# Layer-3 edge attributes gathered in an earlier stage into resident columns, inverse roots moved to ScalarE

**Profiler page.** The page is one execution under the profiler, slowest core; times in us unless marked ns, Lnnn a source line. Parts: engine busy times, 40 slices in busy tenths (PEclk is TensorE's granted clock), DMA queues, the critical chain, the costliest instruction groups (busy, mean ns, idle before and its releaser), DMA issues. The chain is left out here.

```text
span 5399.0 us, 116506 instructions
## 1 busy us (share of the span) xinstructions
PE 4005.7 (74%) x29310; PEld 3537.5 (66%) x29310; DVE 4300.8 (80%) x13362; ACT 2793.8 (52%) x8236; POOL 3115.4 (58%) x2653
## 2 busy tenths in 40 slices
PE   4765888888888888877878755676788477775776
PEld 4664667677777776766677754666787466674665
DVE  6886999999999999987776648999533387776998
ACT  5775555555555555548975535666322133334666
POOL 1112888888888888860025546666455477773232
PEclk8786898888888888889998976656777588777899
DMA  7997111111111111106643336777444233335555
GB/s 204 204 201 154 34 39 31 38 32 38 31 35 35 35 35 35 24 9 204 224 129 63 64 42 226 244 243 244 84 56 54 33 42 43 43 39 158 195 194 174
DMA packets 671979, 541.37 MB, mean 100 GB/s; under 512 B 355764, under 2 KB 526076, under 8 KB 671406
## 3 DMA queue, kind: packets, MB, share of 16 engines
q1 hardware_dynamic: 585630, 463.38, 30.8%
q0 software_dynamic: 86032, 73.97, 9.5%
HBM read 291.83 MB, written 245.21 MB: 99 GB/s over the span
## 5 line engine op out<-in xcount | busy, mean ns | idle before, releaser
L309 ACT ACTIVATE d_H<-d_X,d_shift,d_rstd 128x96 f32<-128x96 f32 (+2 forms) x2352 | 905.4, 463 | 526.3 <-DVE d_shift L304 524.7
L490 PE MATMUL d_psV<-K,d_H 128*96 128x128 f32 (+1 forms) x1568 | 308.7, 330 | 605.4 <-ACT d_H L309 604.1
L699 POOL DMA_INDIRECT e_X<-x,e_index x392 | 440.9, 1125 | 492.3 <-DMA e_index<-idx 366.3
L1652 ACT COPY e_OT<-e_psZ 128x512 f32<-128x512 f32 (+1 forms) x980 | 535.1, 582 | 244.1 <-PE e_psZ L1764 235.5
L1872 DVE TENSOR_TENSOR e_prod<-e_T,e_ak 128x2048 f32<-128x2048 f32 x294 | 654.4, 2281 | 4.7 <-issue 4.4
L1895 DVE TENSOR_REDUCE e_R<-e_prod 128x32 f32<-128x2048 f32 x294 | 653.1, 2278 | 0.0
L490 PEld LDWEIGHTS d_psV<-K,d_H 128*96 128x96 f32 (+1 forms) x1568 | 186.6, 147 | 689.2 <-ACT d_H L309 548.6
L1630 POOL TENSOR_TENSOR e_outer_v<-e_ak 128x1024 f32<-128x1024 f32 x294 | 607.8, 2467 | 0.7 <-PE e_psZ L1764 0.7
L1607 POOL TENSOR_TENSOR e_outer_p<-e_XA 128x1024 f32<-128x1024 f32 x294 | 570.0, 1967 | 7.4 <-PE e_psZ L1764 5.6
L250 DVE BATCH_NORM_STATS2 d_bn<-d_X 128x6 f32<-128x160 f32 (+1 forms) x1568 | 414.9, 313 | 145.1 <-POOL d_X L562 64.0
L1777 PE MATMUL e_psU<-e_OT,W 128*64 128x128 f32 x7840 | 457.9, 277 | 0.5 <-ACT e_OT L1652 0.5
(11 more groups left out here) (233 smaller groups left out, 11322.6 us busy)
## 6 DMA issues: line engine op xcount, KB each, us to landing
d_X<-x SPq DMA_DIRECT2D x388, 320.0 KB, 6.3
x<-d_Y SPq DMA_DIRECT2D x194, 320.0 KB, 7.9
p<-d_Y SPq DMA_DIRECT2D x97, 384.0 KB
d_Pt<-p SPq DMA_DIRECT2D x97, 384.0 KB
t<-e_zero SPq DMA_DIRECT2D x97, 320.0 KB
d_T<-t SPq DMA_DIRECT2D x97, 320.0 KB
out<-d_Y SPq DMA_DIRECT2D x97, 320.0 KB
e_EQ<-same SPq DMA_DIRECT2D x388, 64.0 KB
```

What stands on the lines that cost most here:

```text
L309: return nc.scalar.activation(out_ap, in_ap, ACT.Relu, bias=self.shift[0:n, b, q:q + 1], scale=self.rstd[0:n, b, q:q + 1])
L490: nc.tensor.transpose(psV[0:96, b % 2, q * n:(q + 1) * n], H[0:n, b, q // 2, at:at + 96], ident[0:n, 0:n])
L699: return pool.indirect_dma_start(out=out_ap, out_offset=None, in_=tab, in_offset=bass.IndirectOffsetOnAxis(ap=index, axis=0))
L1652: nc.scalar.copy(OT[:, t.slot % 2, h, :, 0:n], psZ[:, (h + 1) % 2, :].rearrange("p (c q) -> p c q", c=4)[:, :, 0:n]).then_inc(q["half_out" ...
```

**Starting point.**

| what | value |
| --- | --- |
| time, median of 3 | 5410.95 us (5404.62 to 5413.91) |
| the profiled execution, time | 5400.72 us |
| its span | 5399.0 us |
| busy: TensorE, VectorE, ScalarE, GpSimd | 4005.7, 4300.8, 2793.8, 3115.4 us |
| mean granted TensorE clock | 0.819 |
| from 2440 to 2700 us | layer 1, dense stage |
| from 4400 to 4800 us | layer 3, edges, steady part |

**Task.**

```python
h = jnp.maximum(_layernorm(x, axis=-1), 0.0)
x = x + layer0(h, ...); h = relu(layernorm(x)); x = x + layer1(h, ...)   # the same for layer 2
h = jnp.maximum(_layernorm(x, axis=-1), 0.0)
x = x + layer3(h, node_vec1, node_vec1_n2, node_vec1_n3, edge_attr_4, edge_attr_10, src, dst)
# layer 3; attributes a = node_vec1, c = node_vec1_n2, m = node_vec1_n3, one number per node
x1 = (h * a) @ W_l1_a + (h * c) @ W_l1_c                    # scalar and vector parts apart
weight = silu(edge_attr_10 @ W_fc1) @ W_fc2                 # 192 per edge
gs, gv = x1s[src], x1v[src]
mid0a, mid0b = w0 * gs * e_s, w3 * einsum('euc,ec->eu', gv, e_v) / SQRT3
mid1a, mid1b = w1 * gs * e_v, w2 * gv * e_s
agg = segment_sum([mid0a, mid0b, mid1a, mid1b], dst) / 4
m_ = (agg * a) @ W_l2_a + (agg * c) @ W_l2_c
out = sin(pi/8) * ((h * a) @ W_sc_a + (h * c) @ W_sc_c) + cos(pi/8) * (m_ * m) @ W_l3
```

**Patch.**

`ATT` holds the attributes of sources and targets of all edges. They are gathered by 196 indirect DMAs on GpSimd during the dense stage of layer 1 (`kind == 1`), by indices that stay resident in `IX`. `IX` and the vectors `EV` are loaded in layer 0 in portions, by SyncE, one portion in each of the first steps. In layer 3 the gathers of `NA` and `ND` are gone: VectorE copies two columns per tile out of `AA`, built once at the start of the stage. The Newton steps on VectorE are replaced by a square root on ScalarE, issued for two tiles in every second step, and a reciprocal on VectorE. The pipeline becomes two steps deeper, and `uniq` is loaded two steps ahead of its use instead of five.

```diff
         EV = outer.enter_context(nc.sbuf_tensor("EV", [P, tiles, 3], F32))
+        IX = outer.enter_context(nc.sbuf_tensor("IX", [P, 2, tiles, 2], I32))
+        ATT = outer.enter_context(nc.sbuf_tensor("ATT", [P, 2, tiles, 3], F32))
         ident = K[:, K_IDENT:K_IDENT + P]
         lower = K[:, K_LOWER:K_LOWER + P]
         junk = K[:, K_JUNK:K_JUNK + 1]
...
                 pair_used = sem(f"{tag}_pair_used")
+                if kind == 1:
+                    att_set, att_in = sem("att_set"), sem("att_in")
                 if kind >= 2:
...
                                 nc.gpsimd.tensor_tensor(early[0:n, b % 2, :, 0:n], eq[0:n, b, :, 0:n],
                                                         repeat(lower[0:n, 0:n], 1, 2), ALU.mult).then_inc(ix["masked"], 1)
                         sweep(pool, groups, full_groups, last_parts, STORE, step)
+
+                if kind == 1:
+                    @block.gpsimd
+                    def _(pool):
+                        nc.gpsimd.memset(ATT[:, :, :, :], 0.0).then_inc(att_set, 1)
+                        pool.wait_ge(att_set, 1)
+                        for k in range(tiles):
+                            n = P if k < full_tiles else last_edges
+                            for a in (SRC, DST):
+                                pool.indirect_dma_start(out=ATT[0:n, a, k, :], out_offset=None, in_=nattr,
+                                                        in_offset=bass.IndirectOffsetOnAxis(ap=IX[0:n, a, k, a:a + 1], axis=0)).then_inc(att_in, 16)
+                        pool.wait_ge(att_in, 32 * tiles)
 
                 if kind >= 2:
...
             with nc.cleanup_on_exit(), ExitStack() as ph:
                 tag = "e3"
 
-                GATHER, STATS, MAP, TURN, T_OUT, MIX, MIX_OUT, HID_OUT, FILTER, F_OUT, Z_AT, SUM, Z_OUT, LINEAR, RESULT, ADD = \
-                    1, 3, 4, 5, 6, 7, 8, 9, 10, 11, 12, 13, 14, 15, 16, 17
+                GATHER, STATS, ROOT, SCALES, MAP, TURN, T_OUT, MIX, MIX_OUT, HID_OUT, FILTER, F_OUT, Z_AT, SUM, Z_OUT, LINEAR, RESULT, ADD = \
+                    1, 3, 4, 5, 6, 7, 8, 9, 10, 11, 12, 13, 14, 15, 16, 17, 18, 19
 
                 def sb(name, shape, dt=F32):
                     return ph.enter_context(nc.sbuf_tensor(f"{tag}_{name}", shape, dt))
 
                 def pb(name, shape):
                     return ph.enter_context(nc.psum_tensor(f"{tag}_{name}", shape, F32))
-                e = EdgePhase(ph, tag, x3, SRC, DST, t3, D, (EA4, EA16), (FILTER - 2, SUM - 2, ADD - 5, ADD))
+                e = EdgePhase(ph, tag, x3, SRC, DST, t3, D, (EA4, EA16), (FILTER - 2, SUM - 2, ADD - 2, ADD))
                 norm = Norm(ph, tag, 1)
-                NA, ND, AM = sb("NA", [P, NB, 3]), sb("ND", [P, NB, 3]), sb("AM", [P, NB, 2])
-                na_in, nd_in, el_in = ring_sems(f"{tag}_na_in"), ring_sems(f"{tag}_nd_in"), ring_sems(f"{tag}_el_in")
+                NA, AM, AA = sb("NA", [P, NB, 2]), sb("AM", [P, NB, 2]), sb("AA", [P, tiles, 4])
+                el_in, attributes, na = ring_sems(f"{tag}_el_in"), sem(f"{tag}_attributes"), sem(f"{tag}_na")
...
 
                 @block.sync
                 def _(sp):
-                    def index_used(sp, t):
-                        if positive(t.turn):
-                            sp.wait_ge(e.rows_in[t.slot], t.turn * 16)
-                        if positive(t.turn):
-                            sp.wait_ge(na_in[t.slot], t.turn * 16)
-
-                    def step(tile):
-                        e.loads(sp, tile, index_used, (q["z_ready"], q["dot"]), q["z_turned"])
+                    def step(tile):
+                        e.loads(sp, tile, rows_used(e), (q["z_ready"], q["dot"]), q["z_turned"])
                         t = tile(TURN - 2)
...
                         t = tile(ADD)
                         if t:
                             e.add_rows(pool, t, q["result"])
-                        t = tile(STATS)
-                        if t:
-                            n, b = t.rows, t.slot
-
-                            if positive(t.n - (NB - 1)):
-                                pool.wait_ge(q["mix_out"], t.n - (NB - 1))
-                            pool.sem_inc(e.passed, 1)
-                            gather(pool, NA[0:n, b, :], nattr, e.index[0:n, b, SRC:SRC + 1]).then_inc(na_in[b], 16)
-                        t = tile(Z_OUT)
-                        if t:
-                            n, b = t.rows, t.slot
-
-                            pool.wait_ge(e.uniq_in[t.slot], (t.turn + 1) * 16)
-                            if positive(t.n - (NB - 1)):
-                                pool.wait_ge(q["am"], t.n - (NB - 1))
-                            pool.sem_inc(e.passed, 1)
-                            gather(pool, ND[0:n, b, :], nattr, e.uniq[0:n, b, DST:DST + 1]).then_inc(nd_in[b], 16)
                     sweep(pool, tiles, full_tiles, last_edges, ADD, step)
...
                     dve.wait_ge(pad_zeroed, 1)
                     nc.vector.tensor_copy(FCR1[0:10, :], w("fcr1")).then_inc(padded, 1)
                     nc.vector.tensor_copy(L1S[S:P, :], w("l1_s")).then_inc(padded, 1)
-
-                    def root_steps(t, *steps):
-
-                        if t:
-                            for at in steps:
-                                norm.newton(dve, t, at)
+                    nc.vector.tensor_copy(AA[:, :, 0:2], ATT[:, 0, :, 0:2]).then_inc(attributes, 1)
+                    nc.vector.tensor_tensor(AA[:, :, 2:4], ATT[:, 1, :, 0:2], repeat(ATT[:, 1, :, 2], 2, 2), ALU.mult).then_inc(attributes, 1)
+                    dve.wait_ge(attributes, 2)
+
+                    def attr(t):
+                        return AA[0:t.rows, bass.ds(t.n, 1), :].rearrange("p a c -> p (a c)")
 
                     def step(tile):
                         tn, tr, tx, th, tf, tz = tile(STATS), tile(RESULT), tile(MIX_OUT), tile(HID_OUT), tile(FILTER), tile(Z_AT)
...
                             norm.statistics(dve, tn, [e.X[0:tn.rows, tn.slot, 0, :]])
                         if tr:
                             n, b = tr.rows, tr.slot
-                            dve.wait_ge(nd_in[tr.slot], (tr.turn + 1) * 16)
                             if positive(tr.n - (NB - 1)):
                                 dve.wait_ge(q["result"], tr.n - (NB - 1))
-                            nc.vector.tensor_scalar(AM[0:n, b, :], ND[0:n, b, 0:2], ND[0:n, b, 2:3], None, ALU.mult)\
-                                .then_inc(q["am"], 1)
+                            nc.vector.tensor_copy(AM[0:n, b, :], attr(tr)[:, 2:4]).then_inc(q["am"], 1)
+                        tq = tile(MIX)
+                        if tq:
+                            n, b = tq.rows, tq.slot
+                            if positive(tq.n - (NB - 1)):
+                                dve.wait_ge(q["mix_out"], tq.n - (NB - 1))
+                            nc.vector.tensor_copy(NA[0:n, b, :], attr(tq)[:, 0:2]).then_inc(na, 1)
                         if tf:
 
...
                                                     repeat(e.EA[0:n, b, 1:4], 2, V), ALU.mult).then_inc(q["ve"], 1)
-                        if tn:
-                            norm.widen(dve, tn)
...
                         if tr:
                             n, b = tr.rows, tr.slot
                             dve.wait_ge(q["linear"], tr.n + 1)
...
                             if positive(tr.n):
                                 dve.wait_ge(q["result"], tr.n)
                             nc.vector.tensor_scalar(TA[0:n], psO[0:n, 0:D], AM[0:n, b, 0:1], None, ALU.mult).then_inc(q["part_r"], 1)
-                        root_steps(tn, 9)
                         if tr:
                             dve.wait_ge(q["part_r"], tr.n + 1)
                             nc.vector.scalar_tensor_tensor(e.R[0:n, b, :], psO[0:n, D:2 * D], AM[0:n, b, 1:2], TA[0:n],
                                                            ALU.mult, ALU.add).then_inc(q["result"], 1)
-                        root_steps(tn, 10)
-                        if tn:
-                            norm.newton_shifts(dve, tn)
+                        t = tile(SCALES)
+                        if t:
+                            norm.scales(dve, t)
                     sweep(dve, tiles, full_tiles, last_edges, ADD, step)
 
...
                         t = tile(MIX_OUT)
                         if t:
                             n, b = t.rows, t.slot
-                            act.wait_ge(na_in[t.slot], (t.turn + 1) * 16)
+                            act.wait_ge(na, t.n + 1)
                             act.wait_ge(q["mixed"], t.n + 1)
                             if positive(t.n - 1):
...
                             if positive(t.n - (NB - 1)):
                                 act.wait_ge(q["turned"], t.n - (NB - 1))
                             norm.map(t, HE[0:n, b, S:S + D], e.X[0:n, b, 0, :], 0).then_inc(norm.done, 1)
+                        t = tile(ROOT)
+                        if t and t.slot % 2 == 1:
```

(40 more changed lines are left out.)

**Predicted.** The prediction took GpSimd to bound the layer-3 edges at 5.7 us a tile, then the scatter chain, with 4.75 us taken. It summed 5411 - 93 + 12 - 5 = 5325 us, range 5280 to 5385.

**Outcome.** Change in run time: -2.3%.

| | before | changed |
| --- | --- | --- |
| time, median of 4 | 5412.43 us (5404.62 to 5415.72) | 5283.19 us (5281.7 to 5289.84) |
| ratio, 95% interval | | 0.9766 (0.9749 to 0.9783) |
| span of the profiled execution | 5399.0 us | 5280.9 us |

The account below looks back on a forecast made before the run.

Parts of the forecast that it names:

- GpSimd sets the pace of the layer-3 edges.: Layer-3 edge loop: GpSimd's scatter and three gathers fill 5.7 us a tile; moving two gathers out takes away 2.6 us.
- The Newton steps bring VectorE well below: Layer-3 edges: VectorE, busy 4.5 us a tile, loses nine Newton steps of 0.16 us and falls well below the limit.
- The chain of scatters is the nearest next limit, 4.4 us each.: Layer-3 edges after the change: each scatter waits for the previous landing, 4.4 us each as in the layer-1 edges.
- I take 4.75 us, as ScalarE's bursts stall its consumers.: Layer-3 edges: ScalarE's bursts, one tile in two, raise the pace from 4.4 to 4.75 us a tile, saving 93 us.
- TensorE's 4.3 us lies as near.: Layer-3 edges: TensorE's 4.3 us a tile at a granted clock of 0.80 is as near a limit as the scatters.
- 12 us for the moved gathers in the layer-1 dense stage.: Layer-1 dense stage, bound by ScalarE: 25,000 small descriptors from 196 moved gathers add to DMA load, allowed 12 us.
- The start of layer 0 gets 5 us shorter.: Layer 0: index loads in portions hide under the layer and shorten its start; 5 us taken off the total.

**Why the direction was right and the gain was larger than forecast.**

The forecast was 5325 us, 86 us less than before; 5283 was measured, 129 less. The time lies inside the range of 5280 to 5385, near its lower end. The steps:

- **"GpSimd sets the pace of the layer-3 edges."** True, but only half, and the half that was missing is the main lesson. Before, GpSimd filled 5.7 us a tile with a scatter and three gathers, and VectorE had next to no room either: beside its own work and a standstill of 3.0 us once in six tiles it waited 0.25 us a tile for a gather. With the gathers moved and the Newton steps left on VectorE the kernel took 5421.05 us, ratio 0.9995 (0.9985 to 1.0004), 5.65 us a tile. With the root on ScalarE and two gathers, whose results nothing reads, back in the loop it took 5404.11 us, ratio 0.9963, 5.51 us a tile. **The main cause of the gain is that the change took both loads away at once: 5.59 us a tile became 4.37, and the layer-3 edge stage fell from 606.4 to 483.3 us.** These 123.1 us are more than the 118.1 between the two profiled spans, as the other stages together took 5.0 longer.
- **"The Newton steps bring VectorE well below" was read from its busy time alone, 4.5 us of 5.7.** That is the step that failed: the forecast gave the whole gain to the gathers and had no term for VectorE. Busy time left out a standstill of VectorE at each jump back to the head of its loop, 3.0 us once in six tiles in the kernel before, 5.6 with the gathers gone and the Newton steps kept, where VectorE has a copy more to do for each tile. That growth is part of why the gathers alone brought nothing. With the same instructions written out without a loop the kernel took 5337.44 us, ratio 0.9809 against 0.9995, 4.67 us a tile against 5.65. So of VectorE's 5.65 us some 1.0 was the jump, and the rest was an engine that ran from instruction to instruction. The packets that bring code tell the same: one of them starts within each standstill of 3.0 us and two within each of 5.6. There were 40 in 300 us with Newton steps and loop, 6 in the changed kernel, none of them in its shorter loop, which turns without a stop, and 27 when that loop is written for twelve tiles, with stops of 3 us at all four jumps back. The Trainium skill has the rule in "Runtime: NRT & Kernel Launch", section "Instruction fetch mechanics": an engine holds two 16 KiB pages of code, and a taken branch to a target outside them waits for a fetch. The traces agree with it: without a branch the stop of 5.6 us is gone, and the loops that stop have 328 (the kernel before), 344 (with the gathers moved) and 415 (twelve tiles) recorded instructions of VectorE in a turn, waits and register work included, against 217 in the changed kernel, which doesn't. Their length in bytes was not measured.
- **"The chain of scatters is the nearest next limit, 4.4 us each."** Right: 4.37 us were measured. With odd and even tiles scattered to two tables, so that each waits for the one before the last (and half of the results are left out of the sum), the loop took 3.87 us and the kernel 5237.27 us, ratio 0.9656, against 0.9766 for the changed kernel.
- **"I take 4.75 us, as ScalarE's bursts stall its consumers."** The term mis-sized. The loop sits on the chain, 0.38 us a tile below what I took, 37 us over 98 tiles, the largest single error. It doesn't account for the difference of 43 us by itself. The pace before was 5.59 us and not 5.7, which takes 11 us back, and the stage saved 123 us in the end where 93 were forecast; the 12 us allowed for the moved gathers were not spent; and 14.8 us were lost in two stages that the change doesn't touch. That these partly cancel is luck: without the 14.8 us the time would have been some 5268 us, below the range. ScalarE was busy for 242 of 300 us in the changed kernel. Only with a root in every step did it become the limit: 296 of 300 us, 4.81 us a tile, 5343.67 us, ratio 0.9852.
- **"TensorE's 4.3 us lies as near."** It was no limit. At 4.37 us a tile it was busy for 252 of 300 us, which is 3.7 us a tile, at a granted clock of 0.97 instead of 0.79. A busy time at a low granted clock is not a floor.
- **"12 us for the moved gathers in the layer-1 dense stage."** They cost nothing that shows: from VectorE's first instruction of that stage (2436.99 us before, 2428.11 now) to the start of layer 1's edges (2766.4, 2757.7) it took 329.4 us before and 329.6 now. I had taken 25,000 small descriptors; the trace has 6272 packets for the 196 gathers, 32 each, with 4.1% of the DMA engines' time. GpSimd issued the last at 2673.8 us, before the stage's end.
- **"The start of layer 0 gets 5 us shorter."** Right: from GpSimd's first instruction of the stage (493.04 us before, 489.42 now) to VectorE's first of the next (2436.99, 2428.11) it took 5.3 us less. GpSimd's first gather came 12.4 us after that first instruction before (at 505.46) and 2.7 us after it now (492.11). The reading that the index no longer queues behind the load of all edges' vectors fits this; no run shows it alone. Layer 1's edges start 8.7 us earlier than before; 3.6 of these come from the dense stage in front, which is unchanged.

What stays open is the 8.0 us that the layer-2 edges and the 6.8 us that the last dense stage took longer, with code that the change doesn't touch. In the six experiments, which all have the changed code up to layer 2, the layer-2 edges took 467.5 to 474.8 us against 462.8 in the one profile of before. No run was made for it.

**What to carry to other kernels.**

Busy time below the pace doesn't show that an engine has room: look at its idle time for waits that come back once per turn of a loop with no cause shown, and at the instruction packets in the same window. Where two engines are near the same limit, taking work off one of them can measure as nothing, and this says nothing on the pair; undo each half alone before judging a half, and look at what a half adds elsewhere (here a copy on VectorE and 2.6 us more of standstill in each turn). The pace after the limit is gone is best taken from a stage that already has the shape to be (here the scatters of layer 1, 4.4 us forecast and 4.37 found), without an allowance for worries that no row shows.

**What the hardware showed that was not expected.**

- A jump back in a loop of six tiles with Newton steps stopped VectorE for 3.0 us with one packet of code fetched meanwhile (the kernel before) and for 5.6 us with two (one more operation a tile). With the Newton steps out of the body the stop vanished altogether. The recorded instructions of a turn, waits and register work included, were 328, 344 and 217.
- A load of an activation table took 1283 ns, and the next function started behind it at once:

```profile
4504.09 0.54 ACT L311 ACTIVATE e_HE<-e_X,e_shift,e_rstd 128x160 f32<-128x160 f32 x1
...
4504.64 1.28 ACT L265 ACT_TABLE_LOAD   x1
...
4505.94 0.48 ACT L265 ACTIVATE e_var<-e_mv,K 128x1 f32<-128x1 f32 x2
```

The Trainium skill, "ScalarE: Activation LUTs", section "What ACT_TABLE_LOAD costs", gives about 1283 ns for the load, with which this trace agrees, and about 1380 ns of drain on top for each switch, which it doesn't show here: 0.02 us lie between the load and the root, 0.01 between the function before and the load. With two switches for two tiles that is 1.28 us a tile of ScalarE and not 2.66.
- TensorE's granted clock in the layer-3 edges followed no busy share: it was 0.79 at 224 busy us of 300 in the kernel before and 0.99 at 226 of 300 in the kernel with a root in every step. The kernels at 5.5 us a tile or more had 0.76 to 0.79, those at 4.8 or less 0.95 to 0.99. These are averages over 300 us. Why, these runs don't tell.
